# Attention scores ordered by the reduction's work, and a causal mask moved from TensorE to GpSimd

## The edit

- The transposed scores (`E`) of a task are no longer placed greedily. Each gets a due point on a scale of estimated VectorE work of the maxima: they are spread evenly from 3.6 us of that work after the end of the task's own maxima to 3.6 us after the end of the next task's. `T` stands after the next task's first maximum step, not its second, and `V` steps are issued two blocks at a time.
- The mask of the transposed scores is no longer added by matmuls (4 for each diagonal unit and head pair). GpSimd multiplies the diagonal columns of the exp's result, read as int32, by 0 or 1 in place, and `V` of such a block waits for that.
- The mask of the maxima is written before the scores, in one set of 4 matmuls for both head pairs where a step holds two.
- GpSimd's preparations of biases, expert shares and binary weights, which stood between the tasks of attention 0, are put into the projection ahead of it; ScalarE's two sums for the binary weights likewise.

```diff
+ROWS_AFTER = 3.6
+VALUES_TOGETHER = 2
...
+def maximum_cost(layer, qc, i):
+    _, _, per, _, _, keys = maximum_units(layer, qc)[i]
+    return 2 * per * keys / 0.96e3 + 0.15
...
     for k, (g, qc) in enumerate(tasks):
         units = [("M", k, i) for i in range(len(maximum_units(layer, qc)))]
+        seen += sum(maximum_cost(layer, qc, i) for _, _, i in units)
+        ends.append(seen + ROWS_AFTER)
         if k:
-            units.insert(2, ("T", k - 1))
+            units.insert(1, ("T", k - 1))
...
+            for i in range(len(units)):
+                second.append(("E", k, n, i))
+                due["E", k, n, i] = ends[k] + (ends[k + 1] - ends[k]) * done / count
+                done += 1
...
-        if s[3] == 0 and len(values) > 1:
-            delayed.append(values.pop(0))
...
+        if s[3] == 0 and len(values) > VALUES_TOGETHER:
+            for _ in range(VALUES_TOGETHER):
+                delayed.append(values.pop(0))
...
-        at, which = min(options)
-        s = (second, first)[which].pop(0)
+        s = second[0] if second else None
+        if s is None or first and s[0] == "E" and due[s] > seen:
+            s = first.pop(0)
+        else:
+            second.pop(0)
...
             nc.gpsimd.memset(val[:], 1.0).then_inc(ones_set, 1)
+            pool.wait_ge(masks_loaded, 16 * len(masks))
+            nc.gpsimd.tensor_scalar(t["seen"][:], t["unseen"], 0.0, None, ALU.is_ge).then_inc(t["seen_made"], 1)
+            pool.wait_ge(t["seen_made"], 1)
+            for step in (prepare_biases, prepare_shares, prepare_binary):
+                step(pool)
...
+        if layer == 0:
+            sizes_of(act)
...
+    def add_masks(s, per, width, here, table):
+        columns = here.stop - here.start
+        for part in range(2):
+            for half in range(2):
+                at = slice(ROWS * half, ROWS * half + ROWS)
+                nc.tensor.matmul(psum[:, slot_bank(s) + half, 0:per * width].rearrange("p (a c) -> p a c", a=per)[:, :, here],
+                                 t["eyes"][at, part],
+                                 table[at, part:part + 1, 0:columns].to_broadcast([ROWS, per, columns]),
+                                 start=part == 0, stop=False, skip_group_check=True)
...
-                    for part in range(2 if diagonal else 0):
-                        for half in range(2):
-                            last = nc.tensor.matmul(places[half][:, 0:diagonal], t["eyes"][halves[half], part],
-                                                    t["earlier_queries"][halves[half], part, 0:diagonal],
-                                                    start=False, stop=part == 1, skip_group_check=True)
...
-                pe.wait_ge(scores_free, unit_end[s[1:]])
+                if diagonal:
+                    pe.wait_ge(prob_masked, masked_no[s[1:]])
+                else:
+                    pe.wait_ge(scores_free, unit_end[s[1:]])
...
+    def mask(pool, b):
+        k, n = b
+        v, (_, q0, q1, diagonal) = block_no[b], blocks_of(layer, tasks[k][1])[n]
+        block = prob[:, v % PROBS].rearrange("p a h q -> p (a h) q")[:, :, 0:diagonal].bitcast(I32)
+        seen = t["seen"][:, 0:diagonal].rearrange("p (h q) -> p h q", h=1).to_broadcast([P, GH, diagonal])
+        pool.wait_ge(scores_free, unit_end[b])
+        nc.gpsimd.tensor_tensor(block, block, seen, ALU.mult).then_inc(prob_masked, 1)
```

More of the change, by code:

```diff
@@ L61 @@
 SLOTS = 3
-LEAD = 0.4
+ROWS_AFTER = 3.6
+VALUES_TOGETHER = 2
 PROBS = 4
@@ L146, in retired_by @@
     return ({0: 2, 1: 2} if layer == 0 else {1: 2, 2: 2, 0: 1}).get(i)
+def maximum_cost(layer, qc, i):
+    _, _, per, _, _, keys = maximum_units(layer, qc)[i]
+    return 2 * per * keys / 0.96e3 + 0.15
 def plan(layer):
     tasks = tasks_of(layer)
-    first, second = [], []
+    first, second, due = [], [], {}
+    seen, ends = 0.0, []
     for k, (g, qc) in enumerate(tasks):
         units = [("M", k, i) for i in range(len(maximum_units(layer, qc)))]
+        seen += sum(maximum_cost(layer, qc, i) for _, _, i in units)
+        ends.append(seen + ROWS_AFTER)
         if k:
-            units.insert(2, ("T", k - 1))
+            units.insert(1, ("T", k - 1))
         first += units + [("F", k)]
+    first.append(("T", len(tasks) - 1))
+    ends.append(ends[-1])
+    for k, (g, qc) in enumerate(tasks):
         last = k == len(tasks) - 1
-        for n, units in enumerate(score_units(layer, qc)):
-            second += [("E", k, n, i) for i in range(len(units))]
+        parts = score_units(layer, qc)
+        count, done = sum(map(len, parts)), 0
+        for n, units in enumerate(parts):
+            for i in range(len(units)):
+                second.append(("E", k, n, i))
+                due["E", k, n, i] = ends[k] + (ends[k + 1] - ends[k]) * done / count
+                done += 1
             second += [("V", k, n)]
@@ L165, in plan @@
                 second += {6: [("P", k, 1), ("P", k, 2)], 7: [("P", k, 3)]}.get(n, [])
-    first.append(("T", len(tasks) - 1))
     delayed, values, sums = [], [], []
@@ L178, in plan @@
             delayed.append(sums.pop(0)[0])
-        if s[3] == 0 and len(values) > 1:
-            delayed.append(values.pop(0))
-            _, k, n = delayed[-1]
-            if n == len(blocks_of(layer, tasks[k][1])) - 1:
-                sums.append((("O", k), 2))
+        if s[3] == 0 and len(values) > VALUES_TOGETHER:
+            for _ in range(VALUES_TOGETHER):
+                delayed.append(values.pop(0))
+                _, k, n = delayed[-1]
+                if n == len(blocks_of(layer, tasks[k][1])) - 1:
+                    sums.append((("O", k), 2))
     second = delayed + values + [o for o, _ in sums] + [("P", len(tasks) - 1, 0)] * layer + [("O", len(tasks) - 1)]
@@ L194, in take @@
         return slot
+    seen = 0.0
     while first or second:
[L197 to L209, removed]
-        at, which = min(options)
-        s = (second, first)[which].pop(0)
+        s = second[0] if second else None
[3 more added lines that the diff above has]
+            second.pop(0)
+        at = pe
+        if s[0] in "MET":
+            at = max(pe, min(free))
+        if s[0] == "E":
+            at = max(at, rows[s[1]])
+        if s[0] == "V":
+            at = max(pe, ready[s[1:]])
+        if s[0] == "M":
+            seen += maximum_cost(layer, tasks[s[1]][1], s[2])
         out.append(s)
@@ L232, in plan @@
             slot = take(s)
-            pe = at + unit[2] * (q1 - q0 + 2 * diag) / 2.2e3 + 0.03
+            pe = at + unit[2] * (q1 - q0) / 2.2e3 + 0.03
             if s[3] == 0:
@@ L237, in plan @@
             free[slot] = act + 0.1
-            ready[s[1:3]] = act + 0.1
+            ready[s[1:3]] = act + 0.1 + (1.4 if diag else 0.0)
         elif s[0] == "V":
@@ L284, in sandwich @@
             later_keys=[sb(f"later_keys{layer}", [P, 2, masked_keys(layer)], BF16) for layer in range(2)],
-            earlier_queries=sb("earlier_queries", [P, 2, P], BF16),
+            seen=sb("seen", [P, P], I32),
             select=sb("select", [P, PAIRS, 4, 2, 4, HD]),
@@ L316, in sandwich @@
             t["parts"] = parts
+        t["unseen"] = t["prob"][:, 0, 0, 0, 0:P // 2].bitcast(BF16)
         t["heads"] = sb("heads", [P, NG, C])
@@ L491, in project_qkv @@
         t.update(masks_loaded=masks_loaded, late_loaded=late_loaded, weights_loaded=weights_loaded, pool_chain=pool_chain,
-                 pos_loaded=pos_loaded, sizes=sizes, select_made=select_made, early_loaded=early_loaded, binary=binary)
+                 pos_loaded=pos_loaded, seen_made=sem("seen_made"), sizes=sizes, select_made=select_made, early_loaded=early_loaded, binary=binary)
     else:
@@ L497, in project_qkv @@
     weights = [(t["w_qkv"][:, 0], io["w_qkv"][:, 0]), (t["b_v"][:], io["b_v"])]
-    masks = [(t["ident_b"][:], io["ident_b"])]
+    masks = [(t["ident_b"][:], io["ident_b"]), (t["unseen"], io["unseen"])]
     for half in range(2):
         here = slice(ROWS * half, ROWS * half + ROWS)
-        masks += [(t["eyes"][here], io["ident_b"].rearrange("(e p) c -> p e c", e=2)),
-                  (t["earlier_queries"][here], io["unseen"].rearrange("(e p) c -> p e c", e=2))]
+        masks += [(t["eyes"][here], io["ident_b"].rearrange("(e p) c -> p e c", e=2))]
         masks += [(t["later_keys"][each][here], io["mask_row"][:, each, C - masked_keys(each):].rearrange("(e p) c -> p e c", e=2))
@@ L684, in make_select @@
         nc.gpsimd.tensor_copy(t["ones_column"][:], t["ones_column"][:]).then_inc(select_made, 1)
-    def prepare(pool, k):
-        if k in (0, 1, 3):
-            (prepare_biases, prepare_shares, None, prepare_binary)[k](pool)
     chained = [0]
@@ L786, in project_qkv @@
     if layer == 0:
-        t.update(sizes_of=sizes_of, prepare=prepare, position_rows=position_rows)
+        t.update(position_rows=position_rows)
     def transpose(pe, c):
@@ L888, in attend @@
```

(68 more changed lines are left out.)

## What the kernel has to compute

```python
def _L0_attn_ref(x, w_qkv, b_qkv, w_out, b_out):
    qkv = jnp.einsum('bsd,ed->bse', x, w_qkv) + b_qkv
    ...
    scores = jnp.einsum('bhqd,bhkd->bhqk', q, k) / math.sqrt(Hd)
    causal = jnp.triu(jnp.full((S, S), -jnp.inf, dtype=scores.dtype), k=1)
    scores = scores + causal[None, None]
    attn = jax.nn.softmax(scores, axis=-1)
    out = jnp.einsum('bhqk,bhkd->bhqd', attn, v)
    ...

def _L1_attn_ref(hidden_states, w_qkv, b_qkv, w_proj, b_proj):
    ...
    scores = jnp.einsum('bqhd,bkhd->bhqk', q, k) * scale
    ...
    scores = jnp.where(causal[None, None], scores + bias[None], jnp.finfo(scores.dtype).min)
    attn = jax.nn.softmax(scores, axis=-1)
    out = jnp.einsum('bhqk,bkhd->bqhd', attn, v).reshape(B, S, H)
    return out @ w_proj + b_proj
```

## Baseline

| | us |
|---|---|
| median of 3 runs | 467.84 |
| lowest and highest run | 465.97, 487.26 |
| the profiled execution, its own time | 468.33 |
| its span on the slowest core | 466.5 |
| busy in the span: TensorE matmul, VectorE, ScalarE, GpSimd | 379.9, 252.8, 164.7, 78.2 |
| attention 0, from the first maxima to the last sums | about 52 to 222 |
| attention 1 | about 346 to 435 |

### One profiled run, no edit

The page is one execution under the profiler, slowest core; times in us unless marked ns, Lnnn a source line. Parts: engine busy times, 40 slices in busy tenths (PEclk is TensorE's granted clock), DMA queues, the critical chain, the costliest instruction groups (busy, mean ns, idle before and its releaser), DMA issues.

```text
span 466.5 us, 7043 instructions; the slowest of 8 cores (457.4 to 466.5 us)
## 1 busy us (share of the span) xinstructions
PE 379.9 (81%) x2885; PEld 214.6 (46%) x2885; DVE 252.8 (54%) x431; ACT 164.7 (35%) x218; POOL 78.2 (17%) x150
## 2 busy tenths in 40 slices
PE   0799768776797987969897999993977788799935
PEld 0454544333433333424575776663453444445613
DVE  1665774767656565514422653434359756554274
ACT  1245026343262554646310113211320445357322
POOL 4400000972060100404213010001000000000063
PEclk9999979899578695979998999997797598969967
DMA  6160000000000140200574520000020000000001
GB/s 189 28 177 1 2 1 3 15 16 12 3 16 1 37 136 1 61 2 13 134 194 123 183 91 1 0 2 0 0 46 0 3 2 2 3 0 5 1 1 45
DMA packets 14910, 18.10 MB, mean 39 GB/s; under 512 B 4269, under 2 KB 10221, under 8 KB 14878
## 3 DMA queue, kind: packets, MB, share of 16 engines
q1 hardware_dynamic: 13214, 15.48, 11.6%
q0 software_dynamic: 1664, 2.17, 2.0%
HBM read 15.22 MB, written 0.66 MB: 34 GB/s over the span
## 4 chain that ended last, share of the span: by engine, by line
PE 63%; DVE 19%; DMA 7%; issue 4%; POOL 3%; ACT 1%; SPq 1%; POOLq 0%; DVEq 0%
DVE tops L1046 13%; PE psum L1000 13%; PE psum L983 10%; PE psum L808 7%; PE psum L1406 7%; PE psum L959 5%; DMA qT<-topT 4%; PE psum L825 4%; PE psum L1424 3%; PE psum L853 3%; PE psum L964 3%; PE psum L1209 3%; PE psum L988 2%; DMA x<-in_x 2%; POOL rstd L428 1%
## 5 line engine op out<-in xcount | busy, mean ns | idle before, releaser
L1046 DVE TENSOR_REDUCE tops<-psum 128x2 f32<-128x1024 f32 (+3 forms) x120 | 133.2, 1148 | 73.1 <-PE psum L964 60.7
L1021 ACT ACTIVATE prob<-psum 128x1024 f32<-128x1024 f32 (+3 forms) x128 | 111.8, 894 | 146.4 <-PE psum L988 96.2
L983 PE MATMUL psum<-qT,kT 64*128 64x512 f32 (+7 forms) x320 | 73.0, 474 | 27.8 <-DMA qT<-topT 19.4
L959 PE MATMUL psum<-kT,qT 64*128 64x512 f32 (+3 forms) x288 | 70.3, 503 | 14.3 <-DVE tops L1046 11.2
L1000 PE MATMUL psum<-prob,val 128*32 128x512 f32 (+7 forms) x640 | 69.5, 514 | 0.0
L983 PEld LDWEIGHTS psum<-qT,kT 64*128 64x128 f32 x320 | 34.8, 216 | 70.6 <-DMA qT<-topT 24.2
L959 PEld LDWEIGHTS psum<-kT,qT 64*128 64x128 f32 x288 | 33.1, 227 | 43.6 <-DVE tops L1046 19.8
L1080 POOL DMA_DIRECT2D norm<-heads x32 | 16.1, 511 | 147.6 <-ACT heads L1030 147.6
L427 POOL TENSOR_SCALAR shifted<-moments 128x1 f32<-128x1 f32 (+2 forms) x23 | 5.3, 229 | 202.1 <-DVE moments L414 201.5
L964 PE MATMUL psum<-later_keys,eyes 64*128 64x128 bf16 (+1 forms) x384 | 36.8, 279 | 0.0
L988 PE MATMUL psum<-earlier_queries,eyes 64*128 64x128 bf16 (+1 forms) x512 | 34.6, 218 | 0.0
(11 more groups left out here) (115 smaller groups left out, 410.5 us busy)
## 6 DMA issues: line engine op xcount, KB each, us to landing
prob<-in_w_in SPq DMA_DIRECT2D x14, 256.0 KB, 3.7
prob<-in_w_down SPq DMA_DIRECT2D x14, 128.0 KB, 4.0
w_qkv<-in_w_qkv SPq DMA_DIRECT2D x2, 768.0 KB, 8.2
w_qkv<-in_w_in SPq DMA_DIRECT2D x6, 256.0 KB, 4.7
x<-in_x SPq DMA_DIRECT2D x2, 512.0 KB, 6.3
norm<-heads POOLq DMA_DIRECT2D x32, 32.0 KB, 1.9
scratch<-in_w_down SPq DMA_DIRECT2D x8, 128.0 KB, 4.8
normT<-inverses POOLq DMA_DIRECT2D x4, 256.0 KB, 4.7
```

The lines of the kernel that those rows point to most:

```text
L959: last = nc.tensor.matmul(places[half], qT[halves[half], g, qc, a, j * P:(j + 1) * P].bitcast(F32R), kT[halves[half], g, a, k0:k0 + keys]. ...
L983: last = nc.tensor.matmul(places[half], kT[halves[half], g, a, kb * P:(kb + 1) * P].bitcast(F32R), qT[halves[half], g, qc, a, q0 - qc * C: ...
L1021: nc.scalar.activation(prob[:, v % PROBS, a0:a0 + per, :, 0:q1 - q0].rearrange("p a h q -> p h a q"), psum[:, slot_bank(s):slot_bank(s) + ...
L1046: nc.vector.reduce_max(tops[:, k, 0 if masked else 1, :, a0:a0 + per, j], psum[:, slot_bank(s):slot_bank(s) + 2, 0:per * keys] .rearrange( ...
```

## Forecast, written ahead of the run

The prediction took the order of TensorE's steps with a ring of three slots as the limit; gains of 16 us (late tasks), 10 (early tasks), 2 (end of attention 0) and 12 (attention 1) make 40: 428 us, between 408 and 455.

## Timing with the edit

New time over old: 0.963, so faster.

The kernel takes 450.74 us against 468.45 in the same comparison: a ratio of 0.963 (95% interval 0.957 to 0.969), so about 17.5 us or 3.7% faster. The forecast was 428 us, between 408 and 455.

What follows compares the result with a forecast made beforehand.

Steps and rivals of the forecast that it cites:

- The overlap of the two halves: Attention stages: a task's halves, which took turns, run side by side; late tasks of attention 0 fall to 22 us.
- VectorE's 16.4 and a guessed third: Late task of attention 0: VectorE's 16.4 us of work are the floor, the ring's handovers add a third: 22 us.
- The 5.7 us: Late task of attention 0, before the change: VectorE waits 5.7 us for scores.
- ScalarE's 13 us: Late task of attention 0: ScalarE waits 13 us, nearly all for the first transposed scores, held by the maxima's DMA trip.
- The values' delay of two blocks should hide the products: Each task: GpSimd's four products, some 5 us, stay hidden because the values come two blocks later.
- 2 us of gain: End of attention 0, 21 us of which 18.8 are TensorE's: it loses its masks, 2 us.
- 2.2 us of mask matmuls out of each late task: Late tasks of attention 0: the change takes 2.2 us of mask matmuls from between scores and exp.
- The lower clock, named as a risk: Late tasks: short waits hold TensorE at its lower clock, its work fills 28 us again; about 480 us; slower 0.06.
- the sum: Gains added up: late tasks 16 us, early tasks about 10, end of attention 0 2, attention 1 12; together 40 us.
- Attention 1: a term of the wrong size: Attention 1: three tasks go from 21 to about 17.5 us, the end gains 1 to 2; 12 us in all.

## Looking back

### Why the forecast was right in direction and too large

**Main cause.** The new order of TensorE's steps makes the gain, and GpSimd's products give back about a third of it. With the new order and the masks left as matmuls the kernel took 441.7 us against 468.6, a ratio of 0.943 (0.939 to 0.947), 27 us; the whole change took 450.7. With the whole change but the products left out it took 438.5, a ratio of 0.937 (0.931 to 0.943) against 0.963 (0.957 to 0.969): the products cost 2.6%, 12 us. With the mask matmuls beside them they cost 1.5%, 7 us; in that pair the kernel without products also kept the maxima's masks as before. The forecast gain was 40 us, some 22 more than measured; the products hold 12 of these, and attention 1, which gained 6.7 us instead of 12, another 5.

**The overlap of the two halves: right, and its number in part by luck.** The forecast put a late task of attention 0 at 22 us and the early stretch at 47. With the new order and the masks as matmuls the three late tasks took 66.1 us and the early stretch 47.7; in the whole change they took 72.0 and 52.4 on the slowest core. But the 22 us were VectorE's 16.4 and a guessed third, in tasks rid of their mask matmuls, which that run still has. Two readings behind it were off as well. The 5.7 us for which VectorE was said to wait for scores are one form of its instructions; over all forms it waits 11.4 us in that task, and these waits are where the gain comes from: in the three late tasks of the slowest core 32.1 us before, 18.9 after, 16.1 with the masks as matmuls. And ScalarE's 13 us are not nearly all ahead of the first transposed scores: 6.7 us are, the rest is spread over later ones.

```profile
149.77 1.02 ACT L1021 ACTIVATE prob<-psum 128x1024 f32<-128x1024 f32 x1 [6.71 <-PE psum L983]
```

**"The values' delay of two blocks should hide the products": the step that failed.** The forecast priced a product rightly (1.26 us forecast, 1.28 measured) and took its cost as hidden. Inside the tasks that can hold: with the mask matmuls present, the early and late tasks took 47.6 and 65.8 us with products, 47.7 and 66.1 without. But GpSimd works in order, its other work stands in the same line, and at the end of a stage no blocks are left to hide behind.
- At the handover to the experts, the inverse roots of the output's norm stood behind the last task's four products; the experts began 9.9 us after the last sums and not 2.6. With the roots moved ahead of and between the products it was 2.6 again, and the kernel took 446.7 us, a ratio of 0.953 (0.951 to 0.956): 4 us of the loss.
- From the last turned maxima to the last sums it took 22.1 us without products and 26.5 with them (medians of the cores), where the forecast had 2 us of gain. On six of the eight cores all four products of a task stood behind the scaling of the first half, which itself waits for a DMA, and the values waited 1.5 to 3.3 us for them. At the very end the copy of the last sums waited 2.96 us with products and 1.45 without.
- In the early tasks it took 52.1 us with products and 49.2 without (medians, both without the transposed scores' mask matmuls). On six of the eight cores a VectorE instruction of the fourth task was held for 2.3 us beside GpSimd instead of 0.17 (last section); the early tasks take 50.4 to 52.4 us on these, 49.9 and 50.0 on the two others.

**"2.2 us of mask matmuls out of each late task": counted as time, and worth none.** Taking the transposed scores' matmuls out moved the time by +0.5% with the products, and by -0.6% without them (there the maxima's masks differ as well), both inside the intervals. On cores without slow bursts (next paragraph) the three late tasks took 64.6 to 65.7 us without these matmuls and products and 65.6 to 66.2 with the matmuls: some 6.6 us less of them gave at most 1.6, so they ran mostly while TensorE waits anyway. On the others the clock falls where they are gone, and takes that back. With the order of before, moving the masks made the kernel slower, 474.8 us against 468.6, a ratio of 1.014 (1.012 to 1.017), but that run holds the products and their late handover.

**The lower clock, named as a risk, is there, and costs some cores a few microseconds.** Between 60 and 175 us the cores' granted clock is 0.84 to 0.90 in the kernel after and 0.91 to 0.96 with the new order and the masks as matmuls. The first line below is a burst of 16 value matmuls of the kernel after, in a stretch with a granted clock of 0.56 (nearly all at the lower level, 1.2 GHz); the second is the same burst with the masks as matmuls, at 1.00 (2.4 GHz):

```profile
130.87 3.36 PE L1031 MATMUL psum<-prob,val 128*32 128x512 f32 x16
```

```profile
126.68 1.92 PE L1038 MATMUL psum<-prob,val 128*32 128x512 f32 x16
```

Before the slow burst TensorE had waited several times for VectorE and ScalarE (0.85, 0.22 and 0.38 us for itself or its weight loads between 127.2 and 130.3); with the masks as matmuls, mask matmuls stand in such places. Each slow burst is about 1.4 us longer; the slowest core of the kernel after has seven of over 2.4 us in attention 0 (in the last of them TensorE also waits for products), the slowest core with the masks as matmuls none. The Trainium skill, "TensorE: Matmul & The Clock Gate", "What's actually happening", says that the clock is set by how busy TensorE has been; the direction agrees with these rows. The clock does not make the products' cost, though: without products and without matmuls the slow bursts are there as well, three late tasks took 67.5 to 71.4 us on the three cores with two of them early in these tasks and 64.6 to 65.7 on the others, and yet the kernel took 438.5 us.

**The clock in the late tasks before, which the sum leaves out.** The forecast read it (0.75) and gave it no part in the gain. Over the three late tasks it was 0.74, and TensorE was busy 70.3 of 82.2 us; after, it was 0.91 and 55.1 of 72.0, with the masks as matmuls 0.97 and 53.4 of 66.1. In the late tasks no run separates the overlap from this higher clock. In the early ones it can be told: one core of the kernel before had a clock of 0.90, TensorE busy for 43.5 us and the stretch at 56.9 us; with the new order and the masks as matmuls it was 0.91, 42.2 and 47.7. There the overlap makes the gain.

**Bursts of values.** The change issues the values two blocks at a time. In a late task of the kernel after nearly all of VectorE's waiting (1.5, 2.0, 0.7 and 1.7 us) ends right behind such a burst, since no maxima are issued in it. With one block at a time the kernel took 443.9 us, a ratio of 0.949 (0.945 to 0.953), 7 us less than after. The forecast did not see this. Why it helps stays open: the early tasks fell from 52.1 to 50.0 us and the late ones from 68.2 to 65.5 in the median, but the two fastest cores of the kernel after took 50.0 and 65.5 us for them too, so it is the slower cores that gain.

**Attention 1: a term of the wrong size.** The forecast took 21 us for each of three intervals between turned maxima, and 17.5 after. The measured intervals after are 17.8, 16.8 and 16.6. Before they were 21.3, 21.1 and 16.4: the third, with no maxima of a further task behind it, was short already. So 7.6 us came there, the stretch from there to the end grew by 0.9, and of the 12 us 6.7 are left.

**Left open.** From the experts' first product to the first turn of attention 1 the kernel after is 4.0 us shorter than before; no run isolates this. Nor does one separate the maxima's merged masks from the rest; the 2 to 4 us by which attention 1 is shorter in the runs that have them with the new order may be theirs. And no run has the new order without the early preparations; with the order of before and the masks moved, they left the early tasks at 57.4 us (57.2 before).

### What to carry to other kernels

Before work is moved to an engine that seems idle, list what that engine does next and who waits for it: an engine that is 17% busy still takes its work in order, and four products of 1.3 us ahead of a root on the path cost 7 us. Work taken from an engine counts only where that engine does not wait; here 512 matmuls less were worth nothing, while a new order of TensorE's steps, with these matmuls still in it, was worth 27 us. A change of several parts is best forecast part by part, with a sign for each.

### What the runs showed of the hardware

**Small VectorE instructions stretch beside GpSimd.** In the step that joins a task's maxima, an instruction over 16 elements for each partition takes 0.17 us alone, and up to 2.35 us beside GpSimd (2.27 on the slowest core of after). Its timeline:

```profile
108.16 1.94 POOL L1126 DMA_DIRECT2D norm<-heads  x4
...
109.17 2.27 DVE L1089 SCALAR_TENSOR_TENSOR rest<-tops,topp 128x16 f32<-128x16 f32 x1
...
110.12 1.28 POOL L1105 TENSOR_TENSOR prob<-prob,seen 128x512 int32<-128x512 int32 x1
```

The VectorE instruction ends at 111.44, 0.04 us after GpSimd's product. Without products no such instruction took over 0.74 us in the early tasks. The Trainium skill, "SBUF — State Buffer", "SBUF: two separate sides", says that VectorE and GpSimd share a pair of ports under an exclusive lock, held for a whole instruction, which a VectorE instruction with two SBUF inputs needs against a GpSimd one that reads SBUF; the end of the row agrees. Why it is held from 109.17 on, while GpSimd still issues DMAs, is not shown: on core 1 the same instruction took 0.17 us beside these issues. The maxima, read from PSUM, are not stretched: 1.22 us for 1024 columns before and after. The stretching costs a late task about 0.4 us, and the last one on the slowest core 3 us, mostly beside the scaling of the first half, where the kernel before loses 1.7.

**Fewer matmuls, lower clock.** In the mean of the span the granted clock (middle of the cores) is 0.88 before, 0.84 with the masks moved under the order of before, 0.89 after, 0.90 after without products, and 0.92 with the new order and the mask matmuls, with or without products. In each pair the kernel with more matmuls in the waits has the higher clock.
